# Routed heads laid out in padded groups of 32 partitions, in a decoder layer on eight cores

## The chip, the cores and the metric

The kernel runs on the 8 cores of one Trainium2 chip. Each core takes 2 of 16 batch items; nothing is exchanged between cores. The metric is the device time of the slowest core in microseconds, the median of the runs.

## The reference, cut to what matters

```python
x = layernorm(x + attn(x))                 # 16 heads of 64, windows of 128, look back 1, rotary, then @ W_out
x = layernorm(x + xattn(x, ctx))           # one head of 256
x = layernorm(x + ffn(x))                  # the routed heads, below

def ffn(x):                                # 16 heads of 16, 256 tokens
    q, k, v = heads(x @ Wq.T + bq), heads(x @ Wk.T + bk), heads(x @ Wv.T + bv)
    q = (q / norm(q) + query_embedding) * softplus(temperature)
    h = softmax(q @ k.T / sqrt(16)) @ v
    gates = softmax(h @ Wr.T + br)                        # 15 routed heads
    routed = gates * top_k_mask(gates, 3) * 3
    sw = softmax(h @ Ws.T + bs)                           # 2
    f = (2 * sw[0] * sw).sum() + (2 * sw[1] * routed).sum()
    return (h * f) @ Wp.T + bp
```

All is fp32. Where the kernel uses single-pass products (type fp32r), it splits both operands into a high and a low part and adds three products.

## The kernel before, in words

Each engine runs a list of steps `name:batch:index` from a table `ORDER`, written out by hand, in just that order; engines wait on each other by semaphores. A core works its two batch items in overlap: the second item's attention runs beside the first's later layers. Item 0 and item 1 are called batch 0 and 1 here.

The steps of batch b: `unit` (12 pieces of the QKV product), `pack` (SyncE moves rotated q and k from SBUF to SBUF), `scores`, `mask`, `exp`, `norm`, `turn`, `values` and `y` for 8 pairs of attention heads, with `y` summing into a bank of its own; `z1`, `norm1`, `x1T`, `xq`, `xk`, `xv`, `cross_*`, `z2`, `norm2` for the cross attention; then the routed heads: `x2T`, `fq`, `fk`, `fv` (split products), `squares`, `newton`, `scaled` (the norm of q), `fqT`, and per quad of four heads `m_scores` (scores with queries on partitions), `m_max` (negated row maximum), `m_turn` (the maxima transposed, so that they can join the contraction as one more row), `m_again` (scores with keys on partitions, less the maximum), `m_exp`, `m_values`, `m_back`; at last `hT`, `gate_logits`, `gate`, `factor`, `ffn`, `sum3`, `norm3`. `split` and `split_out` split weights after their load. `warm` and `warm_again` are products whose result nothing reads.

PSUM has eight banks: `y_bank`, and seven in a ring. `Ring` gives the banks out in TensorE's order: the n-th taking gets bank n modulo 7, and waits until what was taken seven places earlier has been read.

Before, the routed heads' operands lie stacked: `fq_parts` and `fk_parts` hold for each head 3 x 16 rows in a half of 64 partitions (high, low and high of one against high, high and low of the other), and the row of maxima is row 63. Scores of two heads run in the two halves of the array, in fp32r, over 63 and then 64 rows. The rows get there by `stack_k` and `stack_q`, three SBUF-to-SBUF transfers a quad each, and `m_turn` is a transfer too; all are issued by SyncE, in its list. That is 24 + 24 + 8 transfers.

Of the kernel before, what the change touches and what calls it, by code (L numbers as in the profile page):

```python
# [76 lines left out]
def moh_head(i, k, e):  # L77

    return 2 * i + e + k * HT

# [7 lines left out]
        scores:1:2 scores:1:3 values:0:6 turn:1:0 values:0:7 y:0:4 y:0:5 unit:1:7 y:0:6 y:0:7 xv:0:0 unit:1:8  # L90
        unit:1:9 x1T:0:0 unit:1:10 xq:0:0 turn:1:1 unit:1:11 cross_scores:0:0 scores:1:4 scores:1:5 cross_turn:0:0
        turn:1:2 values:1:0 cross_values:0:0 turn:1:3 values:1:1 scores:1:6 y:1:0 scores:1:7 turn:1:4 x2T:0:0 y:1:1
        values:1:2 turn:1:5 values:1:3 fq:0:0 fk:0:0 turn:1:6 y:1:2 values:1:4 values:1:5 turn:1:7 y:1:3 y:1:4
        values:1:6 values:1:7 y:1:5 fqT:0:0 y:1:6 y:1:7 xv:1:0 xk:1:0 x1T:1:0 m_scores:0:0 m_scores:0:1 xq:1:0
        m_scores:0:2 m_scores:0:3 m_turn:0:0 cross_scores:1:0 fv:0:0 m_scores:0:4 cross_turn:1:0 m_scores:0:5
        cross_values:1:0 m_again:0:0 m_again:0:1 m_scores:0:6 m_turn:0:1 m_turn:0:2 m_scores:0:7 m_values:0:0
        x2T:1:0 warm_again:0:0 m_again:0:2 m_again:0:3 m_turn:0:3 fq:1:0 fk:1:0 m_again:0:4 m_values:0:1 m_again:0:5
        fv:1:0 m_again:0:6 m_again:0:7 warm_again:0:1 fqT:1:0 m_values:0:2 m_back:0:0 m_back:0:1 m_back:0:2
        warm_again:0:2 warm_again:0:3 m_scores:1:0 m_scores:1:1 m_values:0:3 m_scores:1:2 m_turn:1:0 m_scores:1:3
        m_scores:1:4 m_back:0:3 warm_again:0:4 m_scores:1:5 warm_again:0:5 m_turn:1:1 m_again:1:0 m_again:1:1 hT:0:0  # L100
        m_scores:1:6 m_turn:1:2 m_values:1:0 gate_logits:0:0 m_again:1:2 m_scores:1:7 m_again:1:3 m_again:1:4
        m_again:1:5 m_turn:1:3 m_values:1:1 ffn:0:0 m_again:1:6 m_values:1:2 m_back:1:0 m_again:1:7 warm_again:0:6
        m_back:1:1 m_values:1:3 m_back:1:2 warm_again:0:7 m_back:1:3 warm_again:0:8 hT:1:0 warm_again:0:9
        gate_logits:1:0 ffn:1:0 warm_again:0:10 warm_again:0:11 warm_again:0:12 warm_again:0:13 warm_again:0:14
# [4 lines left out]
        xT:0:0 split:0:0 split:0:1 split:0:2 split:0:3 unit:0:0 unit:0:1 split:0:4 split:0:5 split:0:6 split:0:7
        unit:0:3 unit:0:5 split:0:8 split:0:9 unit:0:6 unit:0:7 mask:0:0 mask:0:1 norm:0:0 unit:0:9 mask:0:2  # L110
        norm:0:1 mask:0:3 norm:0:2 unit:0:11 xT:1:0 mask:0:4 mask:0:5 values:0:0 norm:0:3 norm:0:4 values:0:1
        unit:1:0 unit:1:1 split_out:0:0 mask:0:6 soft:0:0 soft:0:1 split_out:0:1 norm:0:5 unit:1:3 values:0:2
        values:0:3 soft:0:2 unit:1:5 mask:0:7 norm:0:6 mask:1:0 unit:1:6 norm:0:7 values:0:4 mask:1:1 norm:1:0
        values:0:5 mask:1:2 mask:1:3 norm:1:1 values:0:6 values:0:7 z1:0:0 unit:1:7 norm1:0:0 unit:1:9 split:0:10
        xv:0:0 split:0:11 norm:1:2 unit:1:11 cross_scores:0:0 mask:1:4 norm:1:3 mask:1:5 norm:1:4 cross_norm:0:0
        z2:0:0 values:1:0 split:0:12 values:1:1 norm2:0:0 mask:1:6 norm:1:5 mask:1:7 x2T:0:0 norm:1:6 fq:0:0
        values:1:2 values:1:3 squares:0:0 norm:1:7 newton:0:0 newton:0:1 values:1:4 fk:0:0 newton:0:2 values:1:5
        scaled:0:0 values:1:6 values:1:7 fqT:0:0 z1:1:0 norm1:1:0 xv:1:0 m_max:0:0 m_max:0:1 m_max:0:2 m_max:0:3
        cross_scores:1:0 m_max:0:4 m_max:0:5 fv:0:0 cross_norm:1:0 z2:1:0 m_max:0:6 norm2:1:0 m_max:0:7 x2T:1:0
        fq:1:0 squares:1:0 newton:1:0 fk:1:0 newton:1:1 newton:1:2 scaled:1:0 fqT:1:0 fv:1:0 m_back:0:0 m_back:0:1  # L120
        m_back:0:2 m_max:1:0 m_max:1:1 m_max:1:2 m_max:1:3 m_max:1:4 m_back:0:3 m_max:1:5 m_max:1:6 gate:0:0
        m_max:1:7 factor:0:0 m_back:1:0 sum3:0:0 m_back:1:1 m_back:1:2 m_back:1:3 norm3:0:0 gate:1:0 factor:1:0
# [4 lines left out]
        unit:0:4 split:0:9 unit:0:8 exp:0:0 exp:0:1 unit:0:10 exp:0:2 xT:1:0 turn:0:0 turn:0:1 exp:0:3 turn:0:2
        exp:0:4 values:0:0 values:0:1 split:0:10 xk:0:0 split_out:0:0 split:0:11 exp:0:5 turn:0:3 soft:0:0
        split_out:0:1 soft:0:1 turn:0:4 unit:1:2 values:0:2 values:0:3 unit:1:4 exp:0:6 exp:0:7 turn:0:5 exp:1:0
        values:0:4 turn:0:6 turn:0:7 values:0:5 exp:1:1 split:0:12 exp:1:2 turn:1:0 values:0:6 values:0:7 unit:1:8  # L130
        x1T:0:0 xq:0:0 unit:1:10 turn:1:1 cross_scores:0:0 exp:1:3 cross_turn:0:0 exp:1:4 turn:1:2 values:1:0
        values:1:1 turn:1:3 exp:1:5 exp:1:6 x2T:0:0 turn:1:4 exp:1:7 values:1:2 values:1:3 squares:0:0 turn:1:5
        values:1:4 fk:0:0 turn:1:6 turn:1:7 values:1:5 values:1:6 values:1:7 fqT:0:0 x1T:1:0 xk:1:0 xq:1:0
        m_turn:0:0 cross_scores:1:0 cross_turn:1:0 m_exp:0:0 m_exp:0:1 m_turn:0:1 m_values:0:0 m_turn:0:2 x2T:1:0
        m_exp:0:2 m_exp:0:3 squares:1:0 m_turn:0:3 fk:1:0 m_exp:0:4 m_exp:0:5 m_values:0:1 fqT:1:0 m_exp:0:6
        m_values:0:2 m_exp:0:7 m_turn:1:0 m_values:0:3 m_turn:1:1 m_exp:1:0 m_exp:1:1 m_turn:1:2 hT:0:0 m_values:1:0
# [1250 lines left out]
```

## Time and profile before

| | us |
|---|---|
| median of 3 runs | 196.46 |
| lowest and highest | 195.76, 203.89 |
| span of the profiled execution, slowest core | 192.0 |
| spans of the eight cores in it | 186.9 to 192.0 |
| TensorE, VectorE, ScalarE, GpSimd busy in it | 169.2, 129.3, 100.9, 67.1 |

The profiled execution is one of its own; its span counts from the first to the last instruction on the slowest core, and its own time in all is not given, so the median stands for it: 4.5 us lie around the span. A product that shows as x2 is an fp32 product in two records; an fp32r product is one. Ends of products are modelled, so where a sum of their times is wanted, the distance of starts tells more.

### The profile page before, as it was taken

The numbers are of one execution on the slowest core, as the hardware profiler recorded it, in microseconds if no ns is written. First come the engines' busy times: TensorE is split into PE (matmuls) and PEld (weight loads), VectorE is DVE, ScalarE is ACT, GpSimd is POOL, SyncE is SP. The second block draws the span as 40 slices with busy tenths as digits, with TensorE's granted clock in tenths as the row PEclk, the third lists the DMA queues.
The fourth block names the chain that finished last, engine by engine and source line by source line (L and its number), as shares of the span: only waits on it lengthen the run. The fifth ranks groups of instructions, "written<-read, shape, count | busy, mean of one in ns | idle before, by whom it ended". The sixth has DMA issues, their size and how long they took to land.

```text
span 192.0 us, 3907 instructions; the slowest of 8 cores (186.9 to 192.0 us)
## 1 busy us (share of the span) xinstructions
PE 169.2 (88%) x1256; PEld 125.5 (65%) x1256; DVE 129.3 (67%) x397; ACT 100.9 (53%) x289; POOL 67.1 (35%) x108
## 2 busy tenths in 40 slices
...
GB/s 135 258 292 276 193 98 154 303 331 104 0 109 5 37 129 6 2 87 76 108 59 0 3 32 38 86 81 98 2 4 46 101 89 83 15 3 3 39 15 55
DMA packets 17043, 17.09 MB, mean 89 GB/s; under 512 B 1856, under 2 KB 16256, under 8 KB 17024
## 3 DMA queue, kind: packets, MB, share of 16 engines
...
q8 instruction: 10, 0.16, 0.4%
q14 instruction: 9, 0.07, 0.1%
...
## 4 chain that ended last, share of the span: by engine, by line
PE 43%; DVE 14%; SPq 13%; DMA 11%; ACT 8%; issue 8%; POOL 3%; ACTq 0%; DVEq 0%
SPq L421 10%; DMA v<-in_w_qkv 4%; PE y_bank L682 4%; PE bank L654 4%; PE bank L666 4%; PE bank L621 4%; DMA qk_t<-qk_rot 4%; PE y_bank L607 4%; POOL qk_rot L515 3%; DVE wqkv_low L1070 3%; PE bank L801 3%; DVE rope_sin L1131 2%; PE bank L565 2%; PE bank L736 2%; PE bank L593 2%
## 5 line engine op out<-in xcount | busy, mean ns | idle before, releaser
L523 POOL TENSOR_SCALAR probs<-probs,row_inv 128x128 f32<-128x128 f32 x64 | 26.4, 432 | 27.4 <-DVE row_inv L1152 27.4
L887 ACT ACTIVATE probs<-scores,neg_max 128x128 f32<-128x128 f32 x64 | 28.3, 450 | 6.6 <-DVE neg_max L1143 6.1
L515 POOL TENSOR_TENSOR qk_rot<-qk_rot,rope_sin 128x512 f32<-128x512 f32 x16 | 21.7, 1367 | 22.8 <-DVE rope_sin L1131 22.8
L1143 DVE CUSTOM_DVE_ANT_0 scores<-bank,mask_s 128x128 f32<-128x128 f32 x64 | 19.4, 352 | 9.7 <-ACT probs L887 6.2
L1161 DVE TENSOR_REDUCE m_max<-bank 128x2 f32<-128x512 f32 x32 | 20.0, 683 | 5.0 <-PE bank L769 5.0
L989 ACT ACTIVATE m_probs<-bank 128x512 f32<-128x512 f32 x32 | 16.6, 602 | 8.4 <-PE bank L801 4.4
L607 PE MATMUL y_bank<-warm_tile 128*128 128x512 bf16 x64 | 17.6, 417 | 1.3 <-POOL warm_tile L500 1.3
L494 POOL TENSOR_SCALAR var_eps<-moments 128x2 f32<-128x2 f32 x6 | 1.3, 222 | 44.5 <-DVE moments L1028 44.5
L621 PE MATMUL bank<-x_t_high,wqkv_high 128*128 128x256 f32 x64 | 13.5, 292 | 3.2 <-DVE rope_sin L1131 2.5
L899 ACT ACTIVATE probs_t<-bank 128x384 f32<-128x384 f32 x32 | 13.6, 488 | 4.9 <-PE bank L654 4.9
L654 PE MATMUL bank<-ident,probs 128*128 128x128 f32 x96 | 14.8, 286 | 0.7 <-POOL probs L523 0.5
L654 PEld LDWEIGHTS bank<-ident,probs 128*128 128x128 f32 x96 | 10.8, 145 | 4.5 <-issue 2.6
L621 PEld LDWEIGHTS bank<-x_t_high,wqkv_high 128*128 128x128 f32 x64 | 10.2, 188 | 4.5 <-issue 3.0
L1130 DVE TENSOR_TENSOR qk_rot<-bank,rope_s 128x512 f32<-128x512 f32 x16 | 10.9, 681 | 3.2 <-PE bank L621 3.1
L621 PE MATMUL bank<-x_t_high,wqkv_low 128*128 128x256 f32 x64 | 12.7, 279 | 0.0
L621 PE MATMUL bank<-x_t_low,wqkv_high 128*128 128x256 f32 x64 | 12.7, 279 | 0.0
L887 ACT ACTIVATION_READ_ACCUMULATOR probs<-scores,neg_max 128x1 f32 x64 | 12.5, 195 | 0.0
L607 PEld LDWEIGHTS y_bank<-warm_tile 128*128 128x128 bf16 x64 | 6.4, 106 | 8.3 <-issue 2.6
L1131 DVE TENSOR_TENSOR rope_sin<-bank,rope_s 128x512 f32<-128x512 f32 x16 | 10.9, 680 | 0.0
L666 PE MATMUL bank<-probs_t,v 128*64 128x256 f32 x64 | 10.8, 415 | 0.0
L643 PE MATMUL bank<-qk_t 64*128 64x256 f32 x64 | 10.1, 393 | 0.0
L682 PE MATMUL y_bank<-wout_high,o_high 128*128 128x256 f32 x32 | 9.9, 310 | 0.1
(192 smaller groups left out, 386.1 us busy)
## 6 DMA issues: line engine op xcount, KB each, us to landing
...
```

Of the source, the lines that this page charges most:

```text
L421: sp.dma_start(dst[j:P:PARTS + 1, 2 * i:2 * i + 2, :].bitcast(F32), part[2 * D3 * i:2 * D3 * (i + 1), :, :].bitcast(F32)).then_inc(done, 16)
L515: nc.gpsimd.tensor_tensor(tile, tile, rope_sin[n % 2][:, :], ALU.add).then_inc(rot_done, 1)
L523: ins = nc.gpsimd.tensor_scalar(tile, tile, row_inv[:, n % STAT_SLOTS, t:t + 1], 1.0, ALU.mult, ALU.mult)
L607: nc.tensor.matmul(y_bank[:, :], warm_tile[:, 0:P], warm_tile[:, :], start=True, stop=True)
L621: ins = nc.tensor.matmul(bank[:, half * N:(half + 1) * N], (wqkv_high, wqkv_low)[w][:, k, at:at + P], (x_t_high, x_t_low)[mine][:, k, :], ...
L654: ins = nc.tensor.transpose(bank[:, j * P:(j + 1) * P], probs[:, n % P_SLOTS, j * P:(j + 1) * P], ident[:, :])
L666: nc.tensor.matmul(out_rows[e][:, 0:N], v[e][:, 0, :], tiles[e][:, 0:N], start=True, stop=False)
L682: ins = nc.tensor.matmul(y_bank[:, t * C:(t + 1) * C], (o_high, o_low)[mine][:, i % O_SLOTS, t * P:(t + 1) * P], (wout_high, wout_low)[w][ ...
L887: ins = nc.scalar.activation(probs[:, n % P_SLOTS, lo:hi], scores[:, n % S_SLOTS, lo:hi], ACT.Exp, bias=neg_max[:, at, t:t + 1], scale=-1. ...
L989: nc.scalar.activation(m_probs[:, n % MP_SLOTS, :], ring.bank("m_again", b, m)[:, :], ACT.Exp)\
L1143: ins = nc.vector.tensor_tensor_reduce(out=scores[:, n % S_SLOTS, lo:hi], in0=ring.bank("scores", b, h)[:, lo:hi], in1=mask_s[:, lo:hi], s ...
L1161: nc.vector.tensor_reduce(m_max[:, quad % 2, at:at + 2], both(ring.bank("m_scores", b, m)), AX.X, ALU.max, negate=True).then_inc(m_max_don ...
```

## The change

The stacking transfers go. `q_pad` holds q with a token on each partition and a head in 32 columns: 16 of q, one for the negated maximum, 15 unused. `fqT` transposes it in two steps of two quads to `q_t`, where each head has 32 partitions. k comes out in the same layout from the product, as `fwk` is spread to 512 columns with zeros between heads and the bias has a 1.0 in row 16 of each head; `fk` is therefore two steps with twice the columns. `m_max` writes its maximum into column 16 of `q_pad`, and `m_turn` transposes the quad of `q_pad` once more into `q_t`. Both scores are fp32, with four heads abreast in four row tiles of 32, over 16 and then 17 rows; each step takes four banks at once. The low parts of `fq` and `fk` are gone, heads of a quad are now four neighbours. All five orders are new; the 24 `warm_again` steps stay, at other places. SyncE's list after the loads holds only packs, the reloads and the outputs.

```diff
-        fq_parts, fk_parts = (
-            [sb(n, P, H3 // 2, N, dtype=F32R),
-             wqkv_high[:, j, 0:H3 // 2 * N].rearrange("p (s n) -> p s n", n=N)]
-            for j, n in enumerate(("fq_parts", "fk_parts")))
+        q_pad = [sb("q_pad", P, T, H3 * VW)[:, :, :],
+                 qk_rot[:, 0, :, :, :].rearrange("p j s n -> p (j s n)").rearrange("p (t c) -> p t c", t=T)]
+        q_t, k_t = ([sb(n, P, QUADS, N)[:, :, :], v1[:, j, :].rearrange("p (s n) -> p s n", n=N)]
+                    for j, n in enumerate(("q_t", "k_t")))
...
-                    elif name == "stack_k":
-                        sp.wait_ge(parts_set, b + 1)
-                        sp.wait_ge(fk_high_done, b + 1)
-                        stack(fk_parts[b], fk_high, fk_low, 1, i, k_stacked[i], (fk_low_done, b + 1))
...
                     elif name == "m_scores":
-                        pe.wait_ge(k_stacked[i // 2], 16 * PARTS * (b + 1))
-                        pe.wait_ge(q_stacked[i // 2], 16 * PARTS * (b + 1))
-                        bank = [ring.take(pe, "m_scores", b, 2 * i + e) for e in range(2)]
+                        pe.wait_ge(k_t_done, 2 * b + i // 2 + 1)
+                        pe.wait_ge(q_t_done, 2 * b + i // 2 + 1)
+                        bank = [ring.take(pe, "m_scores", b, 4 * i + e) for e in range(4)]
                         for t in range(T):
-                            for e in range(2):
-                                rows = slice(P // 2 * e, P // 2 * (e + 1) - 1)
...
+                            for e in range(4):
+                                rows = slice(VW * e, VW * e + D3)
+                                ins = nc.tensor.matmul(bank[e][:, t * N:(t + 1) * N], q_t[b][rows, i, t * P:(t + 1) * P],
+                                                       k_t[b][rows, i, :], start=True, stop=True,
+                                                       tile_position=(VW * e, 0))
...
                     elif name == "m_turn":
...
+                        for t in range(T):
+                            ins = nc.tensor.transpose(bank[:, t * P:(t + 1) * P], q_pad[b][:, t, i * P:(i + 1) * P],
+                                                      ident[:, :])
...
                     elif name == "m_turn":
...
+                        nc.scalar.activation(q_t[b][:, i, :], ring.bank(*step)[:, 0:N], ACT.Copy).then_inc(m_row_done, 1)
```

The parts of the new orders that the prediction speaks of (batch 1 from `y:1:7` on TensorE; the front on SyncE):

```
tensor  ... unit:0:7 scores:0:0 scores:0:1 unit:0:8 unit:0:9 unit:0:10 scores:0:2 turn:0:0 unit:0:11 turn:0:1
        scores:0:3 values:0:0 values:0:1 xk:0:0 xv:0:0 turn:0:2 scores:0:4 scores:0:5 unit:1:0 ...
        fq:0:0 turn:1:6 fv:0:0 turn:1:7 y:1:4 fk:0:0 y:1:5 values:1:6 values:1:7 fqT:0:0 y:1:6 y:1:7
        m_scores:0:0 xk:1:0 fqT:0:1 fk:0:1 x1T:1:0 m_scores:0:1 xq:1:0 m_scores:0:2 cross_scores:1:0 xv:1:0
        cross_turn:1:0 m_scores:0:3 m_turn:0:0 cross_values:1:0 m_again:0:0 m_turn:0:1 ... m_values:0:0
        x2T:1:0 m_again:0:1 m_back:0:0 m_turn:0:3 fq:1:0 m_again:0:2 m_values:0:1 fk:1:0 fk:1:1 m_values:0:2
        m_again:0:3 m_back:0:1 m_back:0:2 fqT:1:0 fqT:1:1 ... m_scores:1:0 m_values:0:3 fv:1:0 m_back:0:3
        m_turn:1:0 m_scores:1:1 m_again:1:0 m_turn:1:1 m_scores:1:2 m_values:1:0 m_again:1:1 m_turn:1:2 hT:0:0
        m_scores:1:3 m_values:1:1 m_again:1:2 ...
sync    before: load:0:0 xT:0:0 pack:0:0 pack:0:1 load:0:1 pack:0:2 load:0:2 load:0:3 pack:0:3 pack:1:0 ...
        after:  pack:0:0 xT:0:0 load:0:0 pack:0:1 load:0:1 load:0:2 pack:0:2 pack:0:3 load:0:3 pack:1:0 ...
```

`load:0:1` is w_out (1 MB), `load:0:2` cross_w and the context (1 MB), `load:0:3` x again and routed_w (1 MB).

## Rows read from the trace of the kernel before

**Rows 1.** Head of the page.
```profile
span 192.0 us, 3907 instructions; the slowest of 8 cores (186.9 to 192.0 us)
```
**Rows 2.** Busy time by stretch, slowest core: stretch, length, engines (instructions), clock, DMA.
```profile
46.00:118.00 72.00, 70.06 (x558) 58.26 (x557) 52.95 (x181) 48.96 (x158) 38.60 (x67) 1.00 0.22 45
118.00:180.00 62.00, 52.91 (x425) 34.76 (x424) 42.15 (x110) 27.93 (x65) 6.20 (x10) 0.97 0.20 50
```
**Rows 3.** The chain that ended last, shares by engine.
```profile
PE 43%; DVE 14%; SPq 13%; DMA 11%; ACT 8%; issue 8%; POOL 3%; ACTq 0%; DVEq 0%
```
**Rows 4.** The chain in order of time, pieces of batch 1's stacking: start, length, what.
```profile
145.30 0.66 SPq L421
...
161.99 2.13 DMA wqkv_high<-wqkv_low
```
**Rows 5.** Waits from 118 to 192 us: in all, times, longest.
```profile
PE bank L769 <- DMA wqkv_high<-wqkv_low: 2.0, 3, 0.9
...
PE bank L769 <- DMA fk_parts<-wqkv_low: 0.9, 1, 0.9
```
**Rows 6.** Timeline of VectorE: start, length, instruction; z1, maxima, z2, scaled, last h_rows.
```profile
118.38 0.69 DVE L1201 TENSOR_TENSOR z<-y_bank,z 128x512 f32<-128x512 f32 x1 [0.28 <-PE y_bank L682]
...
123.78 2.48 DVE L1161 TENSOR_REDUCE m_max<-bank 128x2 f32<-128x512 f32 x4 [0.58 <-PE bank L769]
...
135.03 0.88 DVE L1210 SCALAR_TENSOR_TENSOR z<-bank,cross_stat,z 128x256 f32<-128x256 f32 x2 [0.29 <-PE bank L736]
...
148.92 0.69 DVE L1281 TENSOR_TENSOR fq<-fq,vectors_s 128x512 f32<-128x512 f32 x1
...
180.00 0.29 DVE L1173 TENSOR_TENSOR h_rows<-bank,h_inv 128x128 f32<-128x128 f32 x1
```
**Rows 7.** Timeline of TensorE: first m_scores and last m_values of batch 1.
```profile
154.94 0.74 PE L769 MATMUL bank<-wqkv_high 63*128 63x256 f32 x8 [0.18 <-DMA wqkv_high<-wqkv_low]
...
177.62 1.07 PE L801 MATMUL bank<-m_probs,qk_t 128*32 128x256 f32 x16
```
**Rows 8.** Timeline of ScalarE: exponentials of batch 1, first and last two of four quads.
```profile
162.48 2.06 ACT L989 ACTIVATE m_probs<-bank 128x512 f32<-128x512 f32 x4 [0.16 <-PE bank L787]
...
171.57 2.06 ACT L989 ACTIVATE m_probs<-bank 128x512 f32<-128x512 f32 x4 [1.86 <-PE bank L801]
...
175.50 2.07 ACT L989 ACTIVATE m_probs<-bank 128x512 f32<-128x512 f32 x4 [1.48 <-PE bank L801]
```
**Rows 9.** The chain in order of time, pieces of TensorE: xk, scores, fq.
```profile
44.11 1.92 PE bank L593 x8
...
99.08 0.43 PE bank L643 x4
...
105.90 1.62 PE bank L574 x12
```
**Rows 10.** Groups by line and shape: busy, mean ns, idle before.
```profile
L997 ACT ACTIVATE h_sums<-bank 128x256 f32<-128x256 f32 x8 | 3.1, 393 | 2.8 <-PE bank L801 2.4 <-PE bank L811 0.5
...
L840 ACT ACTIVATE wqkv_low<-bank 128x512 fp32r<-128x512 f32 x4 | 2.4, 592 | 2.6 <-PE bank L557 2.6
...
L947 ACT ACTIVATE m_row<-bank 8x128 fp32r<-8x128 f32 x8 | 2.1, 261 | 8.5 <-PE bank L778 8.5
```
**Rows 11.** Timeline of SyncE's issues at the front: w_out, pack:0:2, cross_w.
```profile
27.78 0.60 SPq L429 DMA_DIRECT2D m_probs<-in_w_out  x1
29.57 2.73 SPq L465 DMA_DIRECT2D qk_t<-qk_rot  x4
32.34 0.81 SPq L431 DMA_DIRECT2D cross_ws<-in_cross_w  x1
```
**Rows 12.** Timeline of TensorE: scores:0:4.
```profile
38.55 0.49 PE L641 MATMUL bank<-qk_t 64*128 64x128 f32 x4 [2.58 <-DMA qk_t<-qk_rot]
```
**Rows 13.** Busy time by stretch, as rows 2, with GB/s last.
```profile
40.00:42.00 2.00, 2.00 (x12) 0.77 (x8) 1.33 (x10) 0.00 (x0) 0.00 (x0) 0.50 1.08 324
```
**Rows 14.** The tile m_probs up to 60 us: landing of its one load, w_out.
```profile
DMA to landing us min/median/max: 9.0/9.0/9.0
```

More of the change, by code:

```diff
@@ L90 @@
[L90 to L104, printed above, removed]
@@ new lines @@
+        y:0:3 scores:0:7 scores:1:0 values:0:4 values:0:5 unit:1:4 turn:0:6 y:0:4 unit:1:5 turn:0:7 unit:1:6
+        scores:1:1 values:0:6 values:0:7 unit:1:7 y:0:5 turn:1:0 y:0:6 y:0:7 unit:1:8 scores:1:2 scores:1:3
+        values:1:0 unit:1:9 x1T:0:0 unit:1:10 xq:0:0 turn:1:1 unit:1:11 cross_scores:0:0 turn:1:2 scores:1:4
+        scores:1:5 values:1:1 values:1:2 cross_turn:0:0 y:1:0 turn:1:3 y:1:1 cross_values:0:0 turn:1:4 values:1:3
+        scores:1:6 scores:1:7 turn:1:5 y:1:2 x2T:0:0 y:1:3 values:1:4 values:1:5 fq:0:0 turn:1:6 fv:0:0 turn:1:7
@@ new lines @@
+        y:1:4 fk:0:0 y:1:5 values:1:6 values:1:7 fqT:0:0 y:1:6 y:1:7 m_scores:0:0 xk:1:0 fqT:0:1 fk:0:1 x1T:1:0
+        m_scores:0:1 xq:1:0 m_scores:0:2 cross_scores:1:0 xv:1:0 cross_turn:1:0 m_scores:0:3 m_turn:0:0
+        cross_values:1:0 m_again:0:0 m_turn:0:1 warm_again:0:0 warm_again:0:1 m_turn:0:2 warm_again:0:2 m_values:0:0
+        x2T:1:0 m_again:0:1 m_back:0:0 m_turn:0:3 fq:1:0 m_again:0:2 m_values:0:1 fk:1:0 fk:1:1 m_values:0:2
+        m_again:0:3 m_back:0:1 m_back:0:2 fqT:1:0 fqT:1:1 warm_again:0:3 warm_again:0:4 m_scores:1:0 m_values:0:3
@@ L107 @@
+        warm_again:0:18 warm_again:0:19 warm_again:0:20 warm_again:0:21 warm_again:0:22 warm_again:0:23
     """,
     "vector": """
[L109 to L122, printed above, removed]
@@ new lines @@
+        values:0:6 values:0:7 unit:1:7 z1:0:0 norm:1:1 norm1:0:0 mask:1:2 values:1:0 split:0:10 mask:1:3 norm:1:2
+        soft:0:2 unit:1:9 unit:1:11 cross_scores:0:0 norm:1:3 split:0:11 mask:1:4 mask:1:5 norm:1:4 values:1:1
+        split:0:12 values:1:2 cross_norm:0:0 norm:1:5 z2:0:0 values:1:3 mask:1:6 norm2:0:0 mask:1:7 x2T:0:0 norm:1:6
+        norm:1:7 values:1:4 values:1:5 fq:0:0 squares:0:0 newton:0:0 newton:0:1 fv:0:0 newton:0:2 scaled:0:0
+        values:1:6 values:1:7 z1:1:0 m_max:0:0 norm1:1:0 m_max:0:1 m_max:0:2 m_max:0:3 m_max:0:4 cross_scores:1:0
@@ L127 @@
[L127 to L136, printed above, removed]
@@ L137 @@
-        m_exp:1:2 m_exp:1:3 m_turn:1:3 m_exp:1:4 m_exp:1:5 m_values:1:1 gate_exp:0:0 m_exp:1:6 m_exp:1:7
-        m_values:1:2 m_values:1:3 hT:1:0 gate_exp:1:0
+        xT:0:0 split:0:0 split:0:1 split:0:2 split:0:3 split:0:4 split:0:5 split:0:6 split:0:7 unit:0:2 unit:0:4
+        split:0:8 split:0:9 exp:0:0 unit:0:8 exp:0:1 unit:0:10 exp:0:2 turn:0:0 turn:0:1 xT:1:0 values:0:0
+        split_out:0:0 exp:0:3 xk:0:0 values:0:1 turn:0:2 exp:0:4 turn:0:3 split_out:0:1 exp:0:5 split:0:10
+        values:0:2 soft:0:0 values:0:3 unit:1:2 turn:0:4 exp:0:6 turn:0:5 exp:0:7 values:0:4 values:0:5 turn:0:6
@@ new lines @@
+        unit:1:4 exp:1:0 turn:0:7 split:0:11 exp:1:1 values:0:6 values:0:7 turn:1:0 split:0:12 unit:1:8 values:1:0
+        exp:1:2 x1T:0:0 soft:0:1 xq:0:0 exp:1:3 unit:1:10 turn:1:1 cross_scores:0:0 turn:1:2 exp:1:4 values:1:1
+        cross_turn:0:0 values:1:2 turn:1:3 exp:1:5 turn:1:4 values:1:3 exp:1:6 turn:1:5 x2T:0:0 exp:1:7 values:1:4
+        values:1:5 turn:1:6 squares:0:0 turn:1:7 values:1:6 values:1:7 fk:0:0 fqT:0:0 xk:1:0 fqT:0:1 x1T:1:0 fk:0:1
+        xq:1:0 cross_scores:1:0 cross_turn:1:0 m_turn:0:0 m_exp:0:0 m_exp:0:1 m_turn:0:1 m_values:0:0 x2T:1:0
```

208 lines of the change are left out of this document (89 added, 119 removed).

## The prediction

> **What bounds the kernel now.** I read the head and the clocks first: the slowest core spans 192.0 us and the median time is 196.46, so 4.5 us lie outside the span; I work in the span and add 4.5 at the end [rows 1]. Next the busy table by stretch. Between 46 and 118 us TensorE is busy 70.1 of 72.0 us: there nothing but TensorE work or its clock counts. From 118 to 180 us it is busy only 52.9 of 62.0, 5 of it warm products, VectorE 42.2, ScalarE 27.9: no engine is full, so chains of waits decide [rows 2]. The chain of waits gives the queue of SyncE (SPq) 13% of the span [rows 3], and in order of time it names the place: from 145.30 to 161.99 us 25 stacking transfers are issued one after the other, the first in 0.66 us, then 2.1 us of landing [rows 4]. That looks like a prize of 19 us, but the table of waits says otherwise: TensorE's products in m_scores sat idle for those transfers 2.0 + 0.9 us in all [rows 5]. The chain walks through the queue because the queue ended last by a little; other work is just behind. So I cut the kernel into five stages and ask what each becomes.
>
> The marks are: the start of z1 of batch 1 at 118.38, its z2 at 135.03, the end of its scaled at 149.61 [rows 6], its first m_scores at 154.94 [rows 7], its first m_exp at 162.48, the end of its last at 177.57 [rows 8], the end of its last h_rows at 180.29 [rows 6], the end at 192.0 [rows 1]. Stages: 118.4, 36.6, 7.5, 15.1, 2.7 and 11.7 us.
>
> **The change part by part.** *Scores and second scores.* Before, a quad of heads takes 8 single-pass products of 256 columns, two abreast; the trace has 8 of them in 0.74 us, the last taking some 0.28 to drain, so one starts every 0.07 us with its weight load [rows 7]. After, the 8 are fp32, each two records. Two abreast of that kind (L643, four records) take 0.43 us, and four column tiles abreast (L801, 16 records for 8 products) take 1.07 [rows 7, 9]. No row shows four row tiles abreast. Bounds: free sharing gives 2 x 0.43 = 0.86 a quad; no sharing gives 8 x 0.43 = 3.4. It can't be below the old 0.5, as the columns pass four times. I take 0.95, since 16 records at 0.06 to 0.07 us each, the spacing shown, give the same. That is +0.45 for 16 quad steps, +7 us of TensorE work, in a stretch with 9 idle and 5 warm.
>
> *fk, fqT, m_turn.* fk doubles, 24 products for 12; twelve take 1.6 us [rows 9], and half of the extra runs after z1, in gaps. fqT doubles (4 more transposes, some 0.5 us a batch). m_turn transposes 128 rows instead of 8 and its copy goes from 0.26 to 0.39 us [rows 10], 8 times. ScalarE gets fqT twice at 0.59 [rows 10] and fk four pieces for two: +4 us in all, in a stretch where it is 45% busy [rows 2]. VectorE loses both low parts of fk and fqT (0.9 and 0.7 us a batch); its 32 maxima stay at 0.62 us (four in 2.48) [rows 6]. GpSimd swaps one set of fills for a smaller one and is busy 6 of 62 us after 118 [rows 2]; the fills before that stand ahead of its first sum of rotated halves, when it waits anyway, at no cost. SyncE loses 56 issues, behind which only the last outputs stood.
>
> *Stage 1, to z1 of batch 1.* fv of batch 0 moves in front of it: 12 products, +1.4 to +1.6 on a full TensorE [rows 2, 9]. At the front TensorE sat idle 2.58 us until scores:0:4 could start at 38.55 (the transfer pack:0:2), and after that idle the granted clock fell to 0.50, the 1.2 GHz level, in 40 to 42 us [rows 12, 13]. The new order puts values 0 and 1, xk and xv of batch 0 ahead of that point; xv (8 records, 1.9 us [rows 9]) used to run later, in the full stretch, so -1.9 there. VectorE takes unit:0:0 before split:0:1, in an idle stretch, and the first packs leave about 1 us earlier: -0.5 by the time unit:1:0 starts. Sum -1.0. Bounds -3 (the whole stall filled) to +4.5 (below).
>
> *Stage 2, z1 to the first m_scores of batch 1, 36.6 us.* The chain x1T, xq, cross scores, turn, values, x2T, fq, Newton steps, fqT is unchanged; what is queued between its links is new. From z1 to z2 all 16 maxima of batch 0 are put before z2, and m_scores 1, 2, 3 stand before xq, cross_scores and cross_values. Each m_scores needs four of seven banks, so m_scores:0:1 waits for all four maxima of the first quad: xq ends some 0.8 later than before; by z2 I count 17.3 for 16.65, +0.65. From z2 to the end of scaled: 14.6 less the low part of fk (0.9) and a maximum no longer in between (0.3), -1.2. From there to m_scores: 5.3 before, of which the fqT low part, transfers and their issue are a part; after, m_values and m_again of quad 3, its four exponentials (2.06 [rows 8]) and the two fqT copies still lie before it: 3.4, so -1.9. Stage: -2.5, 34.1 us. If the cover of the maxima fails (rival D), each of the three places costs up to 2.5.
>
> *Stage 3, to the first m_exp.* After: scores 0.95, four maxima 2.5, transposes and copy overlapped by the next m_scores (0.95, which must wait for the four maxima), its first maximum 0.65, m_again 0.95, handovers 0.2: 6.2 for 7.5, -1.3.
>
> *Stage 4, four quads of exponentials.* Both kernels hold four m_probs tiles, so exponentials of a quad (2.06) wait for m_values of the one before (1.07): before, 175.50 - 171.57 = 3.93 a quad with handovers [rows 7, 8]. After, m_again takes four banks at once: exponentials, values and products give 4.1, and where its bank was last used by a maximum of the quad after next, up to 0.6 more. I count 4.3, 4.7 and 4.1, plus 2.06: 15.2 for 15.1, +0.1. This is where the removed queue pays nothing: the next thing late is the pair exponential and values.
>
> The Trainium skill (TensorEngine Tiling (Array Packing), Gotcha 1: PSUM Pressure) says that row tiles write different banks and so press on PSUM; by it alone quads wait more, which is the slower rival below.
>
> *Stage 5 and the end.* h_rows, hT, gates, ffn, norm3 have the same instructions: 0. Sum: -1.0 - 2.5 - 1.3 + 0.1 = -4.7, span 187.3, time 191.8.
>
> **The rivals.**
> (B) *The queue's removal pays more.* Bank waits cost nothing: first m_exp 1.0 earlier, the quads at the shown 3.93 (-1.3), stage 2 a further -1, front a further -1: 187.5. For it: VectorE and ScalarE are free a third and half of the time [rows 2]. Against: every quad needs four of seven banks.
> (E) *The front gives it back.* The new order issues w_out, cross_w and c_t, 2.0 MB, ahead of pack:0:2; before, w_out alone was ahead (27.78 against 29.57) [rows 11]. w_out's 1 MB landed in 9.0 us [rows 14]. At that rate 2 MB issued at 26.2 are through at 44 for 38.5 now; TensorE has work for some 1 us of the difference: +4.5, so 196.3. Against: in 40 to 42 us, with several loads in flight, 324 GB/s moved [rows 13], nearly three times that rate, and between the two rates the pack lands at 38 to 40. The Trainium skill (DMA: Bandwidth & Descriptors, HWDGE ordering) says an engine's ring is consumed in order, which is this rival; the 9 us landing agrees, but the later load's overlap with the pack leaves it open.
> (D) *Slower: the banks.* m_scores and m_again each wait until four banks are free, so maxima and exponentials strictly alternate: a quad is 2.5 + 0.95 + 0.7 + 0.95 + 2.06 = 7.2. Three times 2.8 over my 4.4 are +8.4 in stage 4, and two of the three places of stage 2 cost 1 us more: 201. It decides once a take reaches back to a bank of the quad just being read. By the order of the banks it reaches back only to its first two heads.
> (C) *The four row tiles don't run together* (the change doesn't do what it says): 2.5 more in each of 16 quad steps, 39 us, of which idle and warm time in 118 to 180 take 14 to 16: +24, 215. Against: two abreast and four column tiles do share [rows 7, 9].
>
> **How the numbers follow.** Forecast 0.47 at 191.8, own range 188.5 to 195.5 (the bounds of stage 1, half of B's and D's bank terms). B 0.25 at 187.5, E 0.14 at 196.3, D 0.09 at 201, C 0.05 at 215. The range: leaving out C and half of D at the top and a tail of B at the bottom, 185.5 to 199.5. A measurement of this kernel tells from no change about 2%, which is 3.9 us: faster means under 192.5, slower over 200.4. Faster: 0.27 of the forecast and 0.24 of B, 0.51. Slower: C, 0.06 of D, 0.01 of E, 0.12. The rest is 0.37.
>
> **What would show it.** Right: no transfer between z2's load and the output; TensorE's m_scores of a quad within 1.1 us; z1 of batch 1 near 117; its first m_scores 34 us later; exponential quads 4 to 4.7 us apart. C shows as m_scores of 3.4 us a quad. D shows as quads 6 or 7 us apart, with waits of m_again for maxima. E shows as a wait of scores:0:4 for its transfer of over 4 us, and z1 after 120. The prediction is wrong if the full stretch before z1 opens gaps: its two orders share little, and I priced only the moved products.

## The result: 6.6% slower, and the profile after

The changed kernel takes 209.37 us (median of 4 runs, 208.11 to 209.94) where the kernel before took 196.11 in the same call: ratio 1.066, with an interval of 1.060 to 1.072. The forecast was 191.8, in a range of 185.5 to 199.5. The profiled execution took 209.94, of which 207.7 are the span of its slowest core. Ratios leave out runs in which the cores of one die stand apart in clock, which is why e10, where some cores fall to the lower level in the quads and others don't, has none.

The head, the clock line and the chain of the page:

```profile
span 207.7 us, 4128 instructions; the slowest of 8 cores (199.3 to 207.7 us)
...
PEclk9969999967999999999999999999999975555999
...
PE 59%; DVE 16%; DMA 11%; ACT 4%; issue 4%; SPq 3%; POOL 2%; DVEq 0%; ACTq 0%
```

The third line is the chain. SyncE's queue, SPq, fell from 13% [rows 3] to 3%, as the change intends, and TensorE rose from 43 to 59%. The second line says why. Before, TensorE was granted 0.97 of full speed over 118 to 180 us [rows 2]; now four slices near the end stand at 5 tenths. That is the lower of its two levels, 1.2 GHz.

The same five stages as in the prediction, on the slowest core of each profile:

| stage | before | forecast | after |
|---|---|---|---|
| 1: to z1 of batch 1 | 118.4 | -1.0 | 123.4 (+5.0) |
| 2: to its first m_scores | 36.6 | -2.5 | 36.8 (+0.2) |
| 3: to its first m_exp | 7.5 | -1.3 | 7.3 (-0.3) |
| 4: first m_exp to end of last | 15.1 | +0.1 | 23.6 (+8.5) |
| to the last h_rows | 2.7 | 0 | 4.5 (+1.8) |
| end | 11.7 | 0 | 12.2 (+0.5) |

The differences add up to the 15.7 between the spans. Almost all of it lies in two places.

**The quads of batch 1.** Busy time by stretch, columns as in [rows 2]:

```profile
164.00:168.00 4.00, 2.59 (x37) 1.62 (x35) 3.53 (x7) 0.96 (x3) 0.61 (x1) 1.00 0.02 4
168.00:170.00 2.00, 1.78 (x18) 1.20 (x18) 0.00 (x0) 1.76 (x5) 0.00 (x0) 0.78 0.00 0
...
172.00:176.00 4.00, 3.74 (x30) 2.42 (x26) 0.78 (x2) 2.13 (x5) 0.00 (x0) 0.50 0.00 0
...
188.00:192.00 4.00, 4.00 (x21) 2.81 (x14) 1.45 (x10) 2.06 (x4) 0.00 (x0) 0.50 0.00 0
192.00:194.00 2.00, 1.97 (x19) 0.75 (x19) 0.88 (x2) 0.00 (x0) 0.00 (x0) 0.75 0.00 0
```

The clock falls during 168 to 170 and returns during 192 to 194. It falls where TensorE has waits, busy 2.59 of 4 and then 1.78 of 2 us. But it stays low where TensorE has hardly any: 3.74 and 4.00 busy of 4 us. TensorE's timeline shows what this costs one step (start, length, instruction):

```profile
160.14 1.15 PE L733 MATMUL bank<-v 16*128 16x256 f32 x16 [0.35 <-ACT v L805]
...
166.28 1.15 PE L753 MATMUL bank<-v 17*128 17x256 f32 x16 [0.86 <-DVE qk_rot L1113]
...
172.15 2.09 PE L753 MATMUL bank<-v 17*128 17x256 f32 x16
...
179.86 2.09 PE L753 MATMUL bank<-v 17*128 17x256 f32 x16
...
189.32 3.62 PE L522 MATMUL bank<-wp_gate,h_t 128*128 128x256 f32 x8
192.87 1.10 PE L766 MATMUL bank<-m_probs,qk_t 128*32 128x256 f32 x16
```

One m_again takes 1.15 us, then 2.09. On this core, core 2, the level comes back at the end of ffn:0:0 (L522), the first long run of products since the quads began that fills the whole array. On cores 3, 5 and 7 it came back earlier, during the last m_again. ScalarE's exponentials, [rows 8] after the change:

```profile
167.42 2.06 ACT L945 ACTIVATE m_probs<-bank 128x512 f32<-128x512 f32 x4 [2.65 <-PE bank L753]
174.25 2.06 ACT L945 ACTIVATE m_probs<-bank 128x512 f32<-128x512 f32 x4 [1.59 <-PE bank L753]
181.97 2.07 ACT L945 ACTIVATE m_probs<-bank 128x512 f32<-128x512 f32 x4 [1.59 <-PE bank L753]
188.93 2.06 ACT L945 ACTIVATE m_probs<-bank 128x512 f32<-128x512 f32 x4 [1.47 <-PE bank L753]
```

They are 6.8, 7.7 and 7.0 us apart, where 4.3, 4.7 and 4.1 were forecast. All eight cores of the profiled execution show it, with the lower level for 20 to 24 us. In another run of the same kernel one core escaped: core 5 kept a mean clock of 1.000 and spans 189.2 us, where the other seven span 197.1 to 207.2.

**The front.** SyncE's issues, which answer to [rows 11], and the steps on TensorE that answer to [rows 12]:

```profile
29.18 0.60 SPq L407 DMA_DIRECT2D m_probs<-in_w_out  x1
29.82 0.77 SPq L409 DMA_DIRECT2D cross_ws<-in_cross_w  x1
30.64 1.87 SPq L411 DMA_DIRECT2D c_t<-in_ctx_cols  x1
32.64 9.69 SPq L443 DMA_DIRECT2D qk_t<-qk_rot  x8
```

```profile
43.40 3.78 PE L551 MATMUL bank<-c_t,cross_ws 128*128 128x256 f32 x8 [4.86 <-DMA c_t<-in_ctx_cols]
46.98 3.21 PE L522 MATMUL bank<-cross_ws,c_t 128*128 128x256 f32 x8
50.77 0.49 PE L599 MATMUL bank<-qk_t 64*128 64x128 f32 x4
```

xk of batch 0 (L551) stands ahead of scores:0:4 (L599) and waits 4.86 us for the context, which landed 12.7 us after its issue. After that idle time xk and xv run at the lower level, in 3.8 and 3.2 us. scores:0:4 starts at 50.77 instead of 38.55. The cores differ here. On cores 1, 3 and 7 xk waited only 1.3 to 2.7 us and ran at full clock in 1.99 us, and z1 of batch 1 began at 115.6 to 117.1; on the other five xk waited 4.2 to 6.6 us and ran in 3.7 to 3.8, and z1 began at 119.7 to 123.4.

### The profile page after: what moved, and what is told of

Same layout as the page of the kernel before. It is cut to its first block, busy times and chain, and to the rows that moved or that the text cites. A ratio compares the mean times of both kernels' runs of the same rounds, so it can differ in the third digit from the quotient of the medians.

```text
span 207.7 us, 4128 instructions; the slowest of 8 cores (199.3 to 207.7 us)
## 1 busy us (share of the span) xinstructions
PE 187.0 (90%) x1420; PEld 140.9 (68%) x1424; DVE 126.4 (61%) x391; ACT 104.8 (50%) x295; POOL 64.5 (31%) x107
## 4 chain that ended last, share of the span: by engine, by line
PE 59%; DVE 16%; DMA 11%; ACT 4%; issue 4%; SPq 3%; POOL 2%; DVEq 0%; ACTq 0%
DMA c_t<-in_ctx_cols 6%; DMA h_rows<-in_w_qkv 5%; PE bank L753 5%; PE y_bank L640 5%; PE bank L733 4%; PE bank L579 4%; PE bank L766 4%; PE bank L522 4%; PE bank L612 4%; PE y_bank L565 3%; PE bank L624 3%; PE bank L531 3%; DVE wqkv_low L1026 3%; PE bank L551 3%; PE bank L542 2%
## 5 line engine op out<-in xcount | busy, mean ns | idle before, releaser
L483 POOL TENSOR_SCALAR probs<-probs,row_inv 128x128 f32<-128x128 f32 x64 | 26.9, 439 | 25.9 <-DVE row_inv L1108 25.7
L475 POOL TENSOR_TENSOR qk_rot<-qk_rot,rope_sin 128x512 f32<-128x512 f32 x16 | 23.2, 1458 | 27.2 <-DVE rope_sin L1087 27.2
L1099 DVE CUSTOM_DVE_ANT_0 scores<-bank,mask_s 128x128 f32<-128x128 f32 x64 | 18.9, 352 | 2.2 <-PE bank L601 1.6
L565 PE MATMUL y_bank<-warm_tile 128*128 128x512 bf16 x60 | 16.5, 418 | 1.6 <-POOL warm_tile L462 1.3
L579 PE MATMUL bank<-x_t_high,wqkv_high 128*128 128x256 f32 x64 | 14.1, 303 | 3.9 <-DVE wqkv_low L1026 3.9
L1113 DVE TENSOR_REDUCE qk_rot<-bank 128x2 f32<-128x512 f32 x16 | 9.9, 685 | 10.2 <-PE bank L733 10.2
L612 PE MATMUL bank<-ident,probs 128*128 128x128 f32 x96 | 13.2, 274 | 0.0
L1113 DVE TENSOR_REDUCE q_pad<-bank 128x2 f32<-128x512 f32 x16 | 10.1, 682 | 2.9 <-PE bank L733 2.9
L1036 DVE TENSOR_TENSOR o_low<-bank,o_high 128x256 fp32r<-128x256 f32 x16 | 6.6, 422 | 8.0 <-ACT o_high L873 7.7
L1087 DVE TENSOR_TENSOR rope_sin<-bank,rope_s 128x512 f32<-128x512 f32 x16 | 10.9, 680 | 0.0
L579 PEld LDWEIGHTS bank<-x_t_high,wqkv_low 128*128 128x128 f32 x64 | 10.2, 196 | 0.0
## 6 DMA issues: line engine op xcount, KB each, us to landing
m_probs<-in_w_out SPq DMA_DIRECT2D x1, 1024.0 KB, 10.9
```

Of the source, the lines that this page charges most:

```text
L475: nc.gpsimd.tensor_tensor(tile, tile, rope_sin[n % 2][:, :], ALU.add).then_inc(rot_done, 1)
L483: ins = nc.gpsimd.tensor_scalar(tile, tile, row_inv[:, n % STAT_SLOTS, t:t + 1], 1.0, ALU.mult, ALU.mult)
L565: nc.tensor.matmul(y_bank[:, :], warm_tile[:, 0:P], warm_tile[:, :], start=True, stop=True)
L579: ins = nc.tensor.matmul(bank[:, half * N:(half + 1) * N], (wqkv_high, wqkv_low)[w][:, k, at:at + P], (x_t_high, x_t_low)[mine][:, k, :], ...
L612: ins = nc.tensor.transpose(bank[:, j * P:(j + 1) * P], probs[:, n % P_SLOTS, j * P:(j + 1) * P], ident[:, :])
L1087: nc.vector.tensor_tensor(both(rope_sin[n % 2]), both(ring.bank(*step))[:, ::-1, :], rope_s[:, 1:3, :], ALU.mult).then_inc(halves_done, 1)
```

## The experiments

Four theories came out of this. R: the slices of 16 and 17 rows in the quads bring the clock down. G: the gaps bring it down, in which TensorE waits for maxima. B: taking four banks at once makes the quads slow, whatever the clock. For the front, P: the pack itself is late behind 2 MB of loads. Its rival is that xk merely stands in the way.

**e1_rows32.** Both kinds of scores read all 32 rows of a head's group; the rows added hold zeros, so the products, their count and their columns stay. GpSimd clears one tile more.

```diff
-rows = slice(VW * e, VW * e + D3)          # m_scores
+rows = slice(VW * e, VW * (e + 1))
-rows = slice(VW * e, VW * e + SLOT + 1)    # m_again
+rows = slice(VW * e, VW * (e + 1))
+nc.gpsimd.memset(q_pad[b], 0.0).then_inc(q_pad_cleared, 1)   # for batch 1 too
```

> The changed kernel, but both scores contract over all 32 rows of each head's group (the pads are zero, so the result is the same; GpSimd clears the second q_pad too). Columns, records, waits and order stay. In the changed kernel every core shows TensorE at the 1.2 GHz level for some 22 us of batch 1's quads. Theory R (narrow products: an array that uses 16 or 17 of each 32 rows is granted the low level more easily): the low stretch shrinks or goes, the step from first to last exponentials of batch 1 falls from 21.5 us toward 13 to 15, time 200 to 203. Theory G (the gaps of TensorE just before the drop, some 1.6 us within 3, bring it down, whatever the rows): 208.5 to 210.5, same low stretch. Theory B (the banks make the quads slow, the clock only follows): 208.5 to 210.5.

Measured: 200.64 us, ratio 1.029 (1.017 to 1.041), 9 us below the changed kernel. The clock line and two m_again of core 5:

```profile
PEclk9999999966999999999999999999999999999999
```

```profile
165.20 1.15 PE L754 MATMUL bank<-v 32*128 32x256 f32 x16 [0.85 <-DVE qk_rot L1114]
...
175.56 1.15 PE L754 MATMUL bank<-v 32*128 32x256 f32 x16 [0.42 <-DVE qk_rot L1114]
```

The gap ahead of the first is the old one, 0.85 for 0.86, and the step still takes 1.15 us: 32 rows cost no more than 17. But in this profile the level no longer falls, on any core, and the exponentials are 4.93, 5.43 and 4.28 us apart. With the gaps and the takes of banks left as they were, the 9 us are gone, so R held, and neither G nor B makes the big loss alone. That the gaps have a part in starting the fall isn't excluded (see the end of the part on why).

**e2_warm_quads.** The slices stay at 16 and 17 rows; seven of the warm steps that trailed at the end of TensorE's order stand in the quads instead. Each is two bf16 products over 128 rows and 512 columns.

```diff
-m_scores:1:1 m_again:1:0 m_turn:1:1 m_scores:1:2 ... m_again:1:2 ... m_again:1:3
+m_scores:1:1 warm 17 warm 18 m_again:1:0 warm 19 m_turn:1:1 warm 20 m_scores:1:2 ... (one of warm 21 to 23
+ahead of each of m_scores:1:3, m_again:1:2, m_again:1:3)
```

> The changed kernel with 7 of the warm_again steps that trail at the end put into batch 1's quads, ahead of m_again 0, 2 and 3, m_turn 1, m_scores 2 and 3 (14 full-width products, 0.22 us each at the high level, 3 us in all, most of it inside waits). Clock theory (R or G): the low stretch goes, first to last exponentials 14 to 16 us instead of 21.5, time 200 to 203. Theory B (banks): TensorE only gets more to do, 209 to 212.

Measured: 200.23 us, ratio 1.032 (1.023 to 1.040), full clock in the quads on all cores. ScalarE's exponentials:

```profile
166.83 2.06 ACT L945 ACTIVATE m_probs<-bank 128x512 f32<-128x512 f32 x4 [2.72 <-PE bank L753]
```

The next follow 5.0, 5.5 and 4.8 us later. It is the same cure by another way, and it shows that the clock costs the 9 us, not the narrow products as such. It can't tell whether the warm products help by their rows or by filling idle time, for they do both. In the last quad the added work costs 0.5 against e1.

**e3_xk_late, e4_load_late, e8_load_only.** Two edits to the front, alone and together.

```diff
 # e3 (tensor; xk follows exp:0:4 on ScalarE, xv follows unit:1:1 on VectorE)
-values:0:1 xk:0:0 xv:0:0 turn:0:2 scores:0:4 scores:0:5 unit:1:0 unit:1:1
+values:0:1 turn:0:2 scores:0:4 scores:0:5 unit:1:0 unit:1:1 xk:0:0 xv:0:0
 # e8 (sync); e4 has both
-load:0:1 load:0:2 pack:0:2
+load:0:1 pack:0:2 load:0:2
```

> The changed kernel with xk and xv of batch 0 moved behind unit:1:1 on TensorE, ScalarE and VectorE; SyncE's list stays. In the changed kernel xk stood idle 4.9 us for the context's load on the slowest core, and scores:0:4 behind it began at 50.8 us. Theory H (xk at the head of the line blocks what is ready): scores:0:4 begins when its pack has landed, 39 to 43 us, z1 of batch 1 comes 3 to 5 us earlier, time 204.5 to 206.5. Theory P (the pack is late too, behind 2 MB of loads): scores:0:4 begins at 43 to 46, z1 0 to 2 us earlier, 207.5 to 209.5.

> As the one before, and cross_w and the context are loaded behind pack:0:2, as the kernel before had it. Theory P: scores:0:4 begins at 38 to 40 us, time 204 to 206, 2 or more under the one before. Theory H: within 1 us of the one before, up or down, since xk now gets its data about 2 to 4 us later but stands behind other work.

> The changed kernel with only the load group moved behind pack:0:2; xk and xv of batch 0 stay ahead of scores:0:4. Theory (both edits are needed, as xk blocks TensorE until the context has landed, now issued 4 us later): scores:0:4 begins at 46 to 52 us on all cores, time 208 to 212. Rival (the load order alone was the loss): time 201 to 204 as in e4.

Measured: e3 208.28, ratio 1.071 (1.059 to 1.084); e8 208.73, ratio 1.069 (1.059 to 1.079); e4, both, 201.38, ratio 1.035 (1.026 to 1.045). scores:0:4 in e3, core 1, then in e4, core 2:

```profile
43.94 0.80 PE L599 MATMUL bank<-qk_t 64*128 64x128 f32 x4 [6.12 <-DMA qk_t<-qk_rot]
```

```profile
38.92 0.49 PE L599 MATMUL bank<-qk_t 64*128 64x128 f32 x4 [1.47 <-DMA qk_t<-qk_rot]
```

With xk out of the way, the pack itself is waited for, 6.12 us: P held. In e8 the pack is early, but xk still stands ahead and waits for the context, 2.8 to 6.2 us over the cores. The context is issued 3 to 4 us later there, but lands in 6 to 9 us instead of 10 to 14, so xk starts at 38.2 to 42.6, about as in the changed kernel (38.7 to 43.6). These are two waits in series behind one queue: either edit alone buys about nothing, both together 8 us. That is more than expected: e4 came out at 201.4 for 204 to 206. In e4 z1 of batch 1 starts at 113.8 to 115.8 over the cores, where the kernel before has 113.7 to 119.3. In e4 the low clock in the quads stayed on seven cores; core 0 kept the full clock and spans 191.0 us where they span 194.9 to 198.9.

**e5_rows32_load_late.** e1 and e4 together.

> Both repairs at once: all 32 rows in both scores, xk and xv of batch 0 behind unit:1:1, and the second load group behind pack:0:2. The two losses are in different stretches, so if both causes are right they add: from 209.4, 8.8 less for the rows and 8.0 less for the front is 192.6; with full clock on all cores every core should span about 187 to 191, time 192 to 195. If they share a cause (the low clock at the front bringing on that in the quads) the sum comes short: 197 or more.

Measured: 195.65 us, ratio 1.002 (0.997 to 1.007). The two losses add up: by ratios 1.066 - 0.037 - 0.031 is 0.998, against 1.002. In us across calls it comes 3 above the plain sum, just outside the 192 to 195 expected. Both repaired bring the change back to the kernel before, not below it. So the slower rest is in stages 2 to 4, and the next two take it apart.

**e6_lazy_banks** (on e5): a bank is taken just before its first product, instead of four at the head of the step.

```diff
-bank = [ring.take(pe, "m_scores", b, 4 * i + e) for e in range(4)]
+bank = []
 ...
+if t == 0: bank.append(ring.take(pe, "m_scores", b, 4 * i + e))    # m_again alike
```

> As the one before, and m_scores and m_again take each of their four banks just before its first product instead of all four at the start. Theory B (the banks are what keeps batch 1's quads 4.9 to 5.4 us apart where the count said 4.3 to 4.7): the quads come 0.3 to 1 us closer each, 1 to 3 us in all. If the quads wait for the last of the four banks in either case: within 0.5 us of the one before.

Measured: 193.55 us, ratio 0.989 (0.979 to 0.999). The exponentials are 4.67, 4.85 and 4.28 apart on six of the eight cores, 0.8 in all closer, and the first comes 0.5 sooner after m_scores. On cores 1 and 4 the first gap is 6.2, as the level fell there for 3 to 4 us. So B is real, at 1 to 2 us and not 8.

**e7_order_pool** (on e5): orders only.

```diff
-m_scores:0:1 xq:1:0 m_scores:0:2 cross_scores:1:0                     # tensor
+xq:1:0 m_scores:0:1 cross_scores:1:0 m_scores:0:2
-m_max:0:4 cross_scores:1:0                                            # vector
+cross_scores:1:0 m_max:0:4
-z1:1:0 bias3:0:0 v_copy:0:0 z2:1:0 clear:1:0 bias3:1:0                # gpsimd
+bias3:0:0 v_copy:0:0 z1:1:0 z2:1:0 bias3:1:0 clear:1:0
```

> As e5, with two repairs of order after z1 of batch 1. First, xq stands ahead of m_scores:0:1, cross_scores ahead of m_scores:0:2 and of its maxima. Second, GpSimd's sum bias3:0:0 and copy v_copy:0:0 go ahead of z1:1:0 and its fills behind bias3:1:0, since norm1 and norm2 took 1.9 and 2.1 us beside them where 1.25 and 0.74 are seen elsewhere. Theory: z1 to z2 falls from 18.4 to 16 to 17 (order 1.3, GpSimd 0.6), z2 to the first m_scores of batch 1 from 19.3 to 17.9 to 18.2 (GpSimd 1.3); time 3 us below e5, 189 to 192. Rival (the maxima of batch 0 must be done ahead of z2 in any order): z1 to z2 stays above 18, gain 1 to 1.5.

Measured: 193.42 us, ratio 0.989 (0.981 to 0.997). z2 to the first m_scores shrank from 19.3 to 17.9; z1 to z2 only from 18.4 to 17.9, where 16 to 17 were expected. The 1.4 gained behind z2 are VectorE's second scaling. First e1, beside GpSimd's clears of the two tiles, then this kernel:

```profile
142.80 0.95 POOL L493 MEMSET qk_rot<- 128x1024 f32 x1
...
142.96 2.15 DVE L992 TENSOR_SCALAR x_kept<-z,moments,rstd 128x256 f32<-128x256 f32 x2 [1.22 <-POOL rstd L459]
...
143.69 0.95 POOL L494 MEMSET qk_t<- 128x1024 f32 x1
```

```profile
137.10 0.73 DVE L992 TENSOR_SCALAR x_kept<-z,moments,rstd 128x256 f32<-128x256 f32 x2 [1.24 <-POOL rstd L459]
```

The same two instructions take 2.15 us beside two fills, 1.25 beside one (the changed kernel) and 0.73 alone.

**e9_all.** e5, e6 and e7 together.

> All repairs together: 32 rows, loads and xk late, banks taken one by one, and the order and GpSimd repairs of e7. e6 gained 2.1 and e7 2.2 on e5's 195.65, in different stretches (quads of batch 1; z1 to first m_scores). Theory (they add): 190.8 to 192.2, 1.5 to 2.5% under the kernel before. If the quads now wait for something that comes with the later stage: 192.5 to 193.5.

Measured: 191.88 us, ratio 0.985 (0.971 to 0.999), a little below the kernel before and 17 below the changed one. The quads are 4.67, 4.85 and 4.28 apart.

**e10_all_narrow.** e9, with nothing but the slices back at 16 and 17 rows; the zeros are still written.

```diff
-rows = slice(VW * e, VW * (e + 1))
+rows = slice(VW * e, VW * e + D3)          # m_again: SLOT + 1
```

> As e9, but the scores contract over 16 and 17 rows again; the pads are still cleared, so only the row slices of the two products differ. Theory R (the narrow products bring the low clock level in batch 1's quads): the level falls to 1.2 GHz there again on most cores, the first to the last exponentials take 3 to 7 us longer, time 195 to 200. Theory G (the gaps do it; with the banks taken one by one and the waits shorter it would stay high): within 0.5 us of e9.

Measured: 201.01 us, median of 5 runs from 199.78 to 201.81, 9.1 above e9. Busy time by stretch, e9's core 7 and then e10's core 1:

```profile
140.00:158.00 18.00, 17.62 (x199) 13.09 (x194) 10.81 (x30) 11.32 (x26) 3.10 (x4) 1.00 0.00 1
160.00:180.00 20.00, 18.60 (x195) 11.63 (x195) 11.87 (x42) 11.15 (x25) 0.92 (x2) 1.00 0.00 1
```

```profile
140.00:158.00 18.00, 17.62 (x198) 13.05 (x190) 10.93 (x30) 11.20 (x25) 2.99 (x4) 1.00 0.00 1
160.00:180.00 20.00, 19.77 (x142) 11.84 (x146) 6.80 (x19) 8.08 (x19) 0.00 (x0) 0.50 0.00 1
```

Up to 158 us the two are the same to 0.1 us of TensorE work. Then one has the clock at 0.50 for 20 us and gets through 142 products instead of 195, busier all the while. Five of the eight cores fell (spans 195.3 to 197.5); three did not (189.1 to 190.2, quads as in e9). In this version a core falls or doesn't, with the same program.

**e11_all_two_abreast.** e9, with the heads of a quad two abreast instead of four: are four better?

```diff
-for t in range(T):
-    for e in range(4):
+for p in range(2):
+    for t, e in [(t, 2 * p + e) for t in range(T) for e in range(2)]:
```

> As e9, but the products of a quad are issued two heads abreast (heads 0 and 1, then 2 and 3) instead of four. Where four row tiles share fully, a quad step takes 1.08 us; two abreast it takes 4 x 0.43 = 1.72, but the first two heads are ready at 0.86 and need two banks only. Theory S (issue width matters): quad steps 1.7 us, 16 of them, some 8 of them on the path, +2 to +5 us. Rival (the path runs through maxima, exponentials and banks; the first pair comes early enough): within 1 us.

Measured: 192.84 us, ratio 0.987 (0.973 to 1.000), not to be told from e9. The first exponential comes 0.6 sooner after m_scores (6.2 for 6.8), the first gap between quads is 0.6 longer (5.30). Four abreast is not what this kernel's time hangs on.

**e12_all_fqT_first.** e9, with fqT and m_scores:1:0 ahead of the second scores and values of batch 0's last quad.

```diff
-m_again:0:3 m_back:0:1 m_back:0:2 fqT:1:0 fqT:1:1 ... m_scores:1:0 m_values:0:3
+fqT:1:0 fqT:1:1 m_back:0:1 m_back:0:2 ... m_scores:1:0 m_again:0:3 m_values:0:3
```

> As e9, but fqT of batch 1 is put ahead of m_again:0:3 and of the exponentials of batch 0's last quad, and m_again:0:3 behind m_scores:1:0. Theory (that last quad is what stood between scaled and the first m_scores of batch 1, 4 us, where the forecast counted 3.4): first m_scores of batch 1 comes 1.5 to 2 us earlier, its first exponentials 0.5 to 1.5, time 0.5 to 1.5 below e9. Rival (the exponentials only move behind, and m_turn's copy waits for them): no change or 1 us slower.

Measured: 195.74 us, ratio 1.012 (1.007 to 1.018), 3.9 above e9. m_scores starts 1.4 earlier, but the exponentials of batch 0's last quad now stand behind it on ScalarE, and batch 1's first come 10.5 us after it, for 6.8. On the four cores whose level fell for some us they come 12 to 13 after it. A miss of the theory that what comes before m_scores is the end that counts: the work moved behind it was due at the same place.

## Why the prediction was wrong

**Stage 4, the largest miss (+8.5 for +0.1), and the 1.8 behind it.** The step that failed is the pricing of the quads "at 4.3, 4.7 and 4.1": it took durations from rows at the full clock [rows 7, 8] and had no term for the clock of the stretch. With the products of the quads cut to 16 and 17 rows the granted level was 1.2 GHz for 20 to 24 us of the profiled execution, from about 169 to 193 us on its slowest core. e1, e2 and e10 each turn the long loss of the level on or off by one edit, 9 us each time. None of the rivals named it. The Trainium skill (TensorE: Matmul & The Clock Gate, Part 1) has the clock follow how busy TensorE was, with 1.2 GHz as the idle state. The front of this kernel agrees, with 3.8 us for xk after 4.86 idle. In the quads the trace agrees in part: the level fell where TensorE had waits, busy 2.59 of 4 and 1.78 of 2 us, but it stayed low with TensorE busy 3.74 and 4.00 of 4.

**Stage 4 at the full clock.** e1's quads give 4.93, 5.43 and 4.28: with the exponentials 16.7 us for the 15.2 counted. The term that was too small is the take of four banks, which I let reach back only "up to 0.6"; e6 gives 0.8 of the 1.5 back; the other 0.7 stays open. The 3.93 that the prediction reads for a quad before is the last of three gaps in [rows 8]; the other two are 4.91 and 4.18. Rival D, strict alternation at 7.2 us a quad, is false at the full clock. The changed kernel's 6.8 to 7.7 look just like it; the clock line tells them apart.

**Stage 1 (+5.0 for -1.0).** Two steps failed. The first is the comparison of two rates: I let the pack land at 38 to 40. The loads took 10.9 to 12.7 us to land on the slowest core, and the pack was there only at 41.7 to 43.9 (e3, over the cores); with one load less ahead of it scores:0:4 starts at 36.1 to 39.1 (e4). The Trainium skill (DMA: Bandwidth & Descriptors, HWDGE ordering) has descriptors consumed in ring order on each DMA engine, and e3 against e4 agrees. The second is that xk, which I moved into the stall as a filler at no cost, waits for the last of those loads, 4.86 us, and then runs in 3.78 us at the lower level, for 1.99 at the other. The sum had no term for either. Rival E, which I gave 0.14, named the place. Its size, +4.5, is partly luck: it had scores:0:4 wait for its own transfer, and in the changed kernel scores:0:4 waits behind xk instead. The +5.0 is also one core against one core; by the medians of the eight cores z1 moved from 117.8 to 120.3, by 2.5. The forecast gain itself was too small: with the front repaired z1 starts at 113.4 to 116.5 (e5), by the medians 3 us earlier than before, not 1.

**Stage 2 (+0.2 for -2.5).** z1 to z2 took 18.4 for the 17.3 forecast, z2 to m_scores 18.4 for 16.8: 2.7 missed. I priced GpSimd's fills and copies as idle-time work, "at no cost". VectorE's two scalings, in the kernel before and in the changed one:

```profile
121.35 1.25 DVE L1035 TENSOR_SCALAR z<-z,moments,rstd 128x256 f32<-128x256 f32 x2 [1.21 <-POOL rstd L497]
138.20 0.74 DVE L1035 TENSOR_SCALAR x_kept<-z,moments,rstd 128x256 f32<-128x256 f32 x2
```

```profile
126.34 1.91 DVE L991 TENSOR_SCALAR z<-z,moments,rstd 128x256 f32<-128x256 f32 x2
144.91 1.25 DVE L991 TENSOR_SCALAR x_kept<-z,moments,rstd 128x256 f32<-128x256 f32 x2 [1.22 <-POOL rstd L459]
```

They cost 1.2 more in all, 0.7 of it between z1 and z2. That stretch grew by 1.7 where 0.65 was counted. The rest of it, 1.1, is steps of batch 0 that stand between the links of batch 1's chain. From x1T to xq it is 2.47 us for 1.34 before, as m_scores:0:1 waits there for maxima; the start of cross_scores behind xq, 3.03 for 3.72, gives part of that back. From cross_turn to cross_values it is 1.95 for 1.34, with m_scores:0:3 and m_turn:0:0 between them. z2 starts 0.3 after cross_values' end, behind maxima on VectorE. Past z2, beside 0.5 for the scaling, two things missed. Taking the maximum out of the chain, counted at 0.3, gained nothing, since the scaling waits for GpSimd's rstd as it did (3.15 us, 3.17 before). And from scaled to m_scores it is 3.9 us for 3.4. These are readings of the slowest core of each profile, and no run takes them one by one. e7, which mends both scalings and the order of xq, has 17.9 and 17.9, only 1.0 below the changed kernel.

**Stage 3 (-0.3 for -1.3).** 0.5 is again the take of four banks (e6). The other 0.5 lies between the last maximum and m_scores:1:1, where transposes of m_back and m_turn stand that the sum took as overlapped; e9 has the same 0.5 there.

**What held.** SyncE's queue was not a prize of 19 us: all of the transfers are gone and, with every loss repaired, e9 is 2.4 us below the kernel before by the medians of its own call, with an interval that ends at 0.999. The forecast 191.8 is close to e9's 191.88, but by other sums. Four row tiles do run together, so rival C is false. TensorE's timeline, m_scores:0:0 and what follows it:

```profile
123.26 1.15 PE L733 MATMUL bank<-k_t,q_t 16*128 16x256 f32 x16
124.34 1.99 PE L551 MATMUL bank<-c_t,cross_ws 128*128 128x256 f32 x8
```

A quad's 8 products occupy 1.08 us, for 0.95 counted and 3.4 if they ran one after the other.

**What stays open.** What starts the fall wasn't settled. With 16 and 17 rows of each group of 32, 36 of the 40 cores in the profiles of the changed kernel, e3, e4, e8 and e10 stay at the lower level for 17 to 24 us. With 32 rows the level falls at times too, but comes back soon: on 7 of the 56 cores of e1, e5, e6, e7, e9, e11 and e12, for 3 to 4 us, 7 on one. The kernel before has such a short fall on five of its eight cores. The clock lines of e6's core 1 and of e12's core 7:

```profile
PEclk9999999999999999999999999999999998899999
```

```profile
PEclk9966999999999999999999999999999958999999
```

So what the narrow rows are shown to do is hold the level down, and more often. That they also start the fall, or that the waits for maxima do, is not shown. Why few rows should matter at all, whether m_scores or m_again alone would do it, and what m_values' part is, wasn't tried.
